# Moving and spreading VectorE's combination work over the slots of an expert loop

**Profiler page.** One profiled execution on the slowest core, in us unless ns is written; L12 is line 12 of the kernel. 1 busy time (PEld: TensorE's weight loads), 2 busy tenths in 40 slices (PEclk: granted clock), 3 DMA queues, 4 the chain that ended last, 5 costly groups with the idle time before them and its releaser, 6 DMA issues. The chain is left out here.

```text
span 1000.4 us, 25610 instructions
## 1 busy us (share of the span) xinstructions
PE 870.7 (87%) x7463; PEld 711.9 (71%) x7463; DVE 805.0 (80%) x2271; ACT 720.2 (72%) x1759; POOL 614.2 (61%) x813
## 2 busy tenths in 40 slices
PE   2469999999999999999999998983299999999990
PEld 1347777777776776776777775652199999999990
DVE  2558898899999999999998987867356678887795
ACT  4666888888888887888888565563167688778673
POOL 9100354445676676676867776577346688778774
PEclk9577999999999999999999999995599999999995
DMA  2034454354464454454344454406323444555533
GB/s 58 28 99 125 102 147 107 106 127 97 113 148 106 116 140 111 122 148 111 99 139 119 120 137 132 119 24 152 92 72 100 120 136 134 158 161 146 144 108 95
DMA packets 137336, 115.51 MB, mean 115 GB/s; under 512 B 17633, under 2 KB 125797, under 8 KB 137201
## 3 DMA queue, kind: packets, MB, share of 16 engines
q1 hardware_dynamic: 127984, 96.42, 37.2%
q0 software_dynamic: 8640, 16.93, 5.3%
q10 hardware_dynamic: 576, 0.53, 0.2%
HBM read 61.12 MB, written 52.58 MB: 114 GB/s over the span
## 5 line engine op out<-in xcount | busy, mean ns | idle before, releaser
L603 POOL TENSOR_SCALAR_AFFINE_SELECT b_PT<-b_PT 128x256 f32<-128x256 f32 (+1 forms) x384 | 194.2, 521 | 181.6 <-ACT b_PT L800 178.0
L1123 DVE TENSOR_REDUCE b_m_neg<-b_ps_m 128x2 f32<-128x512 f32 (+1 forms) x384 | 256.5, 681 | 41.0 <-PE b_ps_m L1550 22.3
L800 ACT ACTIVATE b_PT<-b_ps_s 128x512 f32<-128x512 f32 x384 | 223.9, 598 | 55.7 <-PE b_ps_s L1526 27.6
L1956 POOL DMA_INDIRECT results<-e_Y,e_X x142 | 166.2, 1170 | 79.0 <-DVE e_Y L2044 47.0
L643 POOL DMA_INDIRECT slots<-c_pay,b_pos x128 | 131.0, 1023 | 43.6 <-issue 31.0
L2005 ACT ACTIVATE e_h<-e_ps,e_bb 128x256 f32<-128x256 f32 x284 | 112.2, 474 | 56.6 <-PE e_ps L2139 56.3
L2147 PE MATMUL e_ps_y<-c_w,e_h 128*128 x1136 | 140.2, 277 | 0.0
L2147 PEld LDWEIGHTS e_ps_y<-c_w,e_h 128*128 128x128 f32 x1136 | 134.2, 194 | 0.1
L1550 PE MATMUL b_ps_m<-c_QK 128*128 128x256 f32 x512 | 120.8, 325 | 0.0
L1529 PE MATMUL b_ps_s<-c_QK 128*128 128x512 f32 x256 | 117.2, 468 | 1.0 <-ACT b_PT L800 0.9
L1543 PE MATMUL b_ps_m<-c_QK 128*128 128x128 f32 x512 | 97.2, 314 | 0.0
(11 more groups left out here) (230 smaller groups left out, 2125.6 us busy)
## 6 DMA issues: line engine op xcount, KB each, us to landing
c_QK<-qk_scr SPq DMA_DIRECT2D x128, 192.0 KB
qk_scr<-b_qk_hi SPq DMA_DIRECT2D x64, 256.0 KB, 2.7
e_X<-slots SPq DMA_DIRECT2D x71, 130.0 KB, 2.2
qk_scr<-b_qk_lo SPq DMA_DIRECT2D x32, 256.0 KB, 2.9
f_G<-results SPq DMA_DIRECT2D x32, 256.0 KB, 3.3
a_X<-in_L_attn_x_dram SPq DMA_DIRECT2D x16, 256.0 KB, 6.6
x<-a_X SPq DMA_DIRECT2D x16, 256.0 KB
b_X<-x SPq DMA_DIRECT2D x32, 128.0 KB, 5.6
```

The source lines that it names most:

```text
L603: nc.gpsimd.affine_select(out=tri, in_=tri, compare_op=ALU.is_ge, fill=0.0, base=0, pattern=[[0, tri.shape[1]], [1, P]], channel_multiplie ...
L800: nc.scalar.activation(PT[:, g % 2, q % 3], ps_s[:, q % 2], ACT.Exp, scale=HD ** -0.5).then_inc(s_e, 1)
L1123: nc.vector.tensor_reduce(out, scores, AX.X, ALU.max, negate=True).then_inc(s_red, 1)
L1956: nc.gpsimd.indirect_dma_start(dram["results"][:, :], bass.IndirectOffsetOnAxis(X[:, j % NB_X, u, D:D + 1].bitcast(u32), 0), Y[:, n, u, :] ...
```

**Old kernel.**

| what | value |
|---|---|
| median of 3 runs | 1004.47 us (1002.09 to 1006.2) |
| profiled execution, its time and its span | 1002.16 us, 1000.4 us |
| TensorE, VectorE, ScalarE, GpSimd busy in the span | 87%, 80%, 72%, 61% |
| mean granted TensorE clock | 0.937 |
| `residual`, `sums`, `gain`, `last`, mean of one (VectorE, 128x512) | 670, 690, 683, 692 ns |
| `stats`, `means`, mean of one of four (VectorE) | 278, 156 ns |
| `norm`, mean of one of four (ScalarE) | 491 ns |
| `root`, its two operations (GpSimd) | 532, 1097 ns |
| one of the two scatters of a slot (GpSimd) | 1170 ns |
| VectorE's slot work: w1 copy, bias copy, low part, bias, weighting (two) | 695, 242, 423, 415, 2 x 343 ns |

**Reference program.**

```python
h = layernorm(x + o, g1, b1)
probs = softmax(h @ wg); topv, topi = top_k(probs, 2); topv = topv / topv.sum(-1)
h1 = gelu(einsum('bsd,edf->ebsf', h, w1) + bb1)
y = einsum('ebsf,efd->ebsd', h1, w2) + bb2
moe = einsum('ebsd,bse->bsd', y, w)            # w: topv at the two chosen experts
return x1 + layernorm(h + moe, g2, b2)         # x1: the residual stream
```

**Patch.** x1 + b2 (`residual`) is computed in slots 5 to 20, one piece a slot, and its loads of x1 are issued in SyncE's turns 8 to 23 with four semaphores in place of two. The loads of the results are issued in turn `REACH` + 8 (or behind the store that frees the buffer), no longer at `SUM_AT` + 4. The steps of a piece are set further apart. The last 512 tokens become two pieces of 256 tokens each, and every step takes the width of its piece. `norm` signals once a piece. The sums now stand at 21, 24, 29, 32, 37, 40, 45, 48, 51, 57, 60, 63, 66, 71, 76, 86 and 96.

```diff
-REACH = [2 * (LAST[BATCH_OF[2 * g + 1]] + 1) + E - 1 for g in range(NTILE // 4)]
+PARCELS = [(t, 4) for t in range(0, NTILE - 4, 4)] + [(NTILE - 4, 2), (NTILE - 2, 2)]
+REACH = [2 * (LAST[BATCH_OF[(t + n - 1) // 2]] + 1) + E - 1 for t, n in PARCELS]
...
-    for g in range(GROUPS):
-        soonest = REACH[g] + 5
+    for g in range(len(PARCELS)):
+        soonest = REACH[g] + 6
         if at:
-            soonest = max(soonest, at[-1] + (3 if at[-1] < SLOTS else 8))
+            soonest = max(soonest, at[-1] + 3)
         at.append(soonest)
+    for g in range(len(PARCELS)):
+        if at[g] >= SLOTS - 2:
+            at[g] = SLOTS
+            if at[g - 1] >= SLOTS:
+                at[g] = at[g - 1] + (5 if PARCELS[g][1] == 4 else 10)
     return at
...
-LOAD_AT = [max(REACH[g] + NB_X, SUM_AT[g] + 4) for g in range(GROUPS)]
 STATS_AT = [c + 1 for c in SUM_AT]
 MEANS_AT = [c + 2 for c in SUM_AT]
 ROOT_AT = [c + 2 for c in SUM_AT]
 SHIFT_AT = [c + 4 for c in SUM_AT]
 NORM_AT = [c + 5 for c in SUM_AT]
-GAIN_AT = [c + 7 for c in SUM_AT]
-XB_AT = [min(c - 1, SLOTS - 3 + g - 14) for g, c in enumerate(SUM_AT)]
-LAST_AT = [c + 7 for c in SUM_AT]
-STORE_AT = [c + 14 for c in SUM_AT]
+GAIN_AT = [c + 8 for c in SUM_AT]
+LAST_AT = [c + 9 for c in SUM_AT]
+STORE_AT = [c + 16 for c in SUM_AT]
+LOAD_AT = [max(REACH[g] + NB_X, STORE_AT[g - NB_G] + 1 if g >= NB_G else 0) for g in range(len(PARCELS))]
...
-                if s >= NB_X and s % 4 == 0 and (s - NB_X) // 4 < GROUPS:
-                    residual((s - NB_X) // 4)
-                for g in range(GROUPS):
+                if NB_X <= s < NB_X + GROUPS:
+                    residual(s - NB_X)
+                for g in range(len(PARCELS)):
...
             def sums(g):
-                n = g % NB_G
+                n, w = g % NB_G, PARCELS[g][1]
                 dve.wait_ge(s_res[n], 32 * (g // NB_G) + 32)
-                nc.vector.tensor_tensor(G[:, n, 0], G[:, n, 0], G[:, n, 1], ALU.add).then_inc(s_sum, 1)
+                nc.vector.tensor_tensor(G[:, n, 0, 0:w], G[:, n, 0, 0:w], G[:, n, 1, 0:w], ALU.add).then_inc(s_sum, 1)
...
-                for g in range(GROUPS):
-                    if XB_AT[g] == s:
-                        residual(g)
+            def pieces(s):
+                if 5 <= s < 5 + GROUPS:
+                    residual(s - 5)
+                for g in range(len(PARCELS)):
                     if SUM_AT[g] == s:
                         sums(g)
...
```

More of the change, by code:

```diff
@@ L1875, in run_experts @@
         s_out = [sem(f"e_out{k}") for k in range(NB_E)]
-        s_x1 = [sem(f"e_x1{k}") for k in range(2)]
+        s_x1 = [sem(f"e_x1{k}") for k in range(4)]
         s_xb = sem("e_xb")
@@ L1915, in residual @@
             def residual(g):
-                wait(sync, s_x1[g % 2], 16 * (g // 2))
-                sync.dma_start(kept["x1"][:, 4 * g:4 * g + 4, :], x1_t[:, 4 * g:4 * g + 4, :]).then_inc(s_x1[g % 2], 16)
+                wait(sync, s_x1[g % 4], 16 * (g // 4))
+                sync.dma_start(kept["x1"][:, 4 * g:4 * g + 4, :], x1_t[:, 4 * g:4 * g + 4, :]).then_inc(s_x1[g % 4], 16)
             def results(g):
-                n = g % NB_G
+                n, (t, w) = g % NB_G, PARCELS[g]
                 last = REACH[g] - 1
@@ L1925, in results @@
                 for k in range(TOPK):
-                    sync.dma_start(G[:, n, k], r_t[:, k, 4 * g:4 * g + 4, :]).then_inc(s_res[n], 16)
+                    sync.dma_start(G[:, n, k, 0:w], r_t[:, k, t:t + w, :]).then_inc(s_res[n], 16)
             def store(g):
-                n = g % NB_G
+                n, (t, w) = g % NB_G, PARCELS[g]
                 sync.wait_ge(s_last, g + 1)
-                sync.dma_start(out_t[:, 4 * g:4 * g + 4, :], G[:, n, 1]).then_inc(s_store[n], 16)
+                sync.dma_start(out_t[:, t:t + w, :], G[:, n, 1, 0:w]).then_inc(s_store[n], 16)
             for s in range(END + 8):
@@ L1943, in _ @@
             for k in range(NB_G):
-                sync.wait_ge(s_store[k], 16 * len(range(k, GROUPS, NB_G)))
+                sync.wait_ge(s_store[k], 16 * len(range(k, len(PARCELS), NB_G)))
         @block.gpsimd
@@ L1959, in root @@
             def root(g):
-                m = g % 2
+                m, w = g % 2, PARCELS[g][1]
                 pool.wait_ge(s_mv, g + 1)
-                wait(pool, s_norm, 4 * (g - 1))
-                nc.gpsimd.tensor_scalar(var[:, m], mv[:, m, :, 1], LN_EPS, None, ALU.add).then_inc(s_var, 1)
+                wait(pool, s_norm, g - 1)
+                nc.gpsimd.tensor_scalar(var[:, m, 0:w], mv[:, m, 0:w, 1], LN_EPS, None, ALU.add).then_inc(s_var, 1)
                 pool.wait_ge(s_var, g + 1)
-                nc.gpsimd.tensor_tensor(rstd[:, m], var[:, m], power[:, :], ALU.pow).then_inc(s_rstd, 1)
+                nc.gpsimd.tensor_tensor(rstd[:, m, 0:w], var[:, m, 0:w], power[:, 0:w], ALU.pow).then_inc(s_rstd, 1)
             for s in range(END):
-                for g in range(GROUPS):
+                for g in range(len(PARCELS)):
                     if ROOT_AT[g] == s:
@@ L1994, in norm @@
                 for t in ts:
-                    nc.scalar.activation(G[:, n, 1, t, :], G[:, n, 0, t, :], ACT.Identity, bias=shift[:, m, t:t + 1],
-                                         scale=rstd[:, m, t:t + 1]).then_inc(s_norm, 1)
+                    last = nc.scalar.activation(G[:, n, 1, t, :], G[:, n, 0, t, :], ACT.Identity, bias=shift[:, m, t:t + 1],
+                                                scale=rstd[:, m, t:t + 1])
+                if ts[-1] == PARCELS[g][1] - 1:
+                    last.then_inc(s_norm, 1)
             for s in range(END):
@@ L2008, in _ @@
                     gated(s)
-                for g in range(GROUPS):
+                for g in range(len(PARCELS)):
                     if NORM_AT[g] == s:
                         norm(g, (0, 1))
-                    if NORM_AT[g] + 1 == s:
+                    if NORM_AT[g] + 1 == s and PARCELS[g][1] == 4:
                         norm(g, (2, 3))
@@ L2047, in sums @@
             def sums(g):
-                n = g % NB_G
+                n, w = g % NB_G, PARCELS[g][1]
                 dve.wait_ge(s_res[n], 32 * (g // NB_G) + 32)
-                nc.vector.tensor_tensor(G[:, n, 0], G[:, n, 0], G[:, n, 1], ALU.add).then_inc(s_sum, 1)
+                nc.vector.tensor_tensor(G[:, n, 0, 0:w], G[:, n, 0, 0:w], G[:, n, 1, 0:w], ALU.add).then_inc(s_sum, 1)
             def stats(g):
-                m, n = g % 2, g % NB_G
+                m, n, w = g % 2, g % NB_G, PARCELS[g][1]
                 dve.wait_ge(s_sum, g + 1)
                 wait(dve, s_mv, g - 1)
-                for t in range(4):
+                for t in range(w):
                     last = nc.vector.bn_stats(st[:, m, t, :], G[:, n, 0, t, :])
@@ L2068, in shifts @@
             def shifts(g):
-                m = g % 2
+                m, w = g % 2, PARCELS[g][1]
                 dve.wait_ge(s_rstd, g + 1)
-                wait(dve, s_norm, 4 * (g - 1))
-                nc.vector.scalar_tensor_tensor(out=shift[:, m], in0=mv[:, m, :, 0], scalar=-1.0, in1=rstd[:, m],
+                wait(dve, s_norm, g - 1)
+                nc.vector.scalar_tensor_tensor(out=shift[:, m, 0:w], in0=mv[:, m, 0:w, 0], scalar=-1.0, in1=rstd[:, m, 0:w],
                                                op0=ALU.mult, op1=ALU.mult).then_inc(s_sh, 1)
@@ L2076, in residual @@
                 row = kept["x1"][:, 4 * g:4 * g + 4, :]
-                dve.wait_ge(s_x1[g % 2], 16 * (g // 2) + 16)
+                dve.wait_ge(s_x1[g % 4], 16 * (g // 4) + 16)
                 nc.vector.tensor_tensor(row, row, kept["b_b"][:, :, :].to_broadcast([P, 4, D]), ALU.add).then_inc(s_xb, 1)
             def gain(g):
-                n = g % NB_G
-                dve.wait_ge(s_norm, 4 * g + 4)
-                nc.vector.tensor_tensor(G[:, n, 0], G[:, n, 1], kept["g_b"][:, :, :].to_broadcast([P, 4, D]), ALU.mult).then_inc(s_gain, 1)
+                n, w = g % NB_G, PARCELS[g][1]
+                dve.wait_ge(s_norm, g + 1)
+                nc.vector.tensor_tensor(G[:, n, 0, 0:w], G[:, n, 1, 0:w], kept["g_b"][:, :, :].to_broadcast([P, w, D]), ALU.mult).then_inc(s_gain, 1)
             def last(g):
-                n = g % NB_G
+                n, (t, w) = g % NB_G, PARCELS[g]
                 dve.wait_ge(s_gain, g + 1)
[L2088 to L2092, removed]
-                    weights(s)
-                    low(s)
-                if s < SLOTS:
-                    biased(s)
-                if s + 1 < SLOTS:
-                    weights(s + 1)
[L2099 to L2102, removed]
-                    if XB_AT[g] == s:
-                        residual(g)
+                dve.wait_ge(s_xb, t // 4 + 1)
+                nc.vector.tensor_tensor(G[:, n, 1, 0:w], G[:, n, 0, 0:w], kept["x1"][:, t:t + w, :], ALU.add).then_inc(s_last, 1)
+            def pieces(s):
+                if 5 <= s < 5 + GROUPS:
+                    residual(s - 5)
```

(13 more changed lines are left out.)

**Outcome.** Change in run time: -0.72%.

The changed kernel takes 996.67 us (median of 5 runs, 993.88 to 997.2), the one before 1003.15 us (median of 5, 1001.07 to 1006.2); the ratio is 0.9928, with a 95% interval of 0.9906 to 0.995. The profiled execution took 997.2 us, its span is 995.4 us.

A forecast was written before the change was run, and what follows sets the result against it. TensorE was taken to bound the slots as long as VectorE keeps up. The sum was 1004.5 us before, minus 6.5 in the slots, plus 3.4 in the tail: about 1001 us, range 994 to 1007.

The forecast's parts named there:

- 6.5 us won in the slots: Expert slots: of 7 us for matmuls missing from 880 to 960 us, 6.5 come back, with little lost before 880.
- 3.4 us lost in the tail: Tail: 19.7 us of VectorE work behind the last scatter against 14.6, less 1.7 us won; net cost 3.4 us.
- two causes in the slots: Late slots: VectorE stalls from 13.3 us of load waits and from GAIN and LAST sharing a slot; the change removes both.
- the win ahead of it: Tail: piece 13's square root comes behind the last scatter, no longer ahead of it; 1.7 us won.
- The cause of the longer tail: Tail: VectorE's order runs a root, piece 14, both half pieces one after the other and the last store, 19.7 us.
- The way to slower: Slots 5 to 20: x1 loads land late, VectorE waits, nothing is won; 1008 us with the longer tail; slower had 0.08.
- A smaller reading: Slots after the change: no slot's share of VectorE's work on pieces is over 1.4 us.

**Why the prediction was right, and which steps missed.**

The prediction was 1001 us (994 to 1007), made of 6.5 us won in the slots (the 71 expert steps, from about 720 us on) and 3.4 us lost in the tail (what follows the last w2 matmul). The measured time is 996.67 us: faster, as forecast, and inside the range, but by 6.5 us between the medians where the sum had about 3, and by more than 0.5%, which had been given a chance of 0.37, against 0.55 for a change within 0.5%.

The two profiles account for 5.0 of the 6.5 us: 8.5 won in the slots, 4.5 lost in the tail, and 1.0 ahead of the slots, where the change does nothing. The other 1.5 us are the spread of the executions: the profiled one lay 1.0 us under its median before, and 0.5 us over it after. In 24 later runs the kernel before took 1001.83 us, against which the win is 5.2 us. The two terms of the sum missed in opposite directions, by 2.0 us in the slots and 1.1 us in the tail; that they partly cancel is luck.

**The main cause is that the loads of the expert results were issued too late, and that VectorE, which works in order, stood still for them.** Before, VectorE waited 13.3 us ahead of the sums (the additions of the two loaded results of a piece); after, not at all, and the slots took 247.9 instead of 256.4 us. With only the loads issued earlier, by one to five turns of SyncE, and everything else as before, that wait was 0.3 us, the kernel took 994.87 us against 1001.83 (ratio 0.9942, 0.9924 to 0.996), and its slots 248.3 us: 8.1 of the 8.5 us. Without the first ten slots, in which no sum stands and whose time differs between executions, it is 7.3 of 9.0 us. The chain of waits of the kernel before shows how one late load feeds on itself (start, us, what):

```profile
921.36 3.93 DMA f_G<-results
...
927.41 0.53 DVE e_Y L2044 x2
...
938.12 0.55 POOL results L1956
...
939.53 4.87 DMA results<-e_Y,e_X
...
945.14 0.37 SPq L1926
...
945.56 3.72 DMA f_G<-results
...
949.30 0.06 DVE f_G L2050
...
951.23 0.18 DVE e_x_lo L2029
951.46 0.39 PE e_ps L2137
```

SyncE stood at a row load that wants an earlier scatter landed (4.87 us from its start on GpSimd, which had run one scatter after another ahead of it), and only then issued the results' load behind it in its order. VectorE sat for 4.0 us, until 949.3 us, and the w1 copy and the low part for TensorE's next slot stood behind that sum. And the chain comes from the load before that one: it landed at 925.3 us with VectorE waiting, the results of the slot were written at 927.41, their scatters came late on GpSimd, and so the next load was later still.

**Step that missed: two causes in the slots.** The prediction put the stall to the late loads and to VectorE's heavy slots (`gain` and `last` together, additions of x1 + b2 late: 4.7 us of work in a 3.4 us slot). With early loads the heavy slots cost little: with both left in place the slots from the eleventh on took 208.1 us, against 206.3 in the changed kernel. These 1.8 us are ten slots longer by 0.05 to 0.25 us each, every one of them close behind a slot that holds `gain` and `last` together. With the additions alone put back it was 206.6 us, and 996.9 us in all. In the kernel with early loads alone VectorE still waits 51.3 us for ScalarE's copy of the next rows, behind ScalarE's gelu and TensorE's work on the slot before, so that most of a heavy slot can be made up in lighter ones.

Beside late loads the heavy slots matter more. With the loads of the first 13 pieces late again, the changed kernel took 997.84 us. With the additions put back as well it took 1000.23 us, and with `gain` and `last` together instead 1001.42 us. These two are near the time before, but their tails are about 4 us longer. An estimate of what each measure won ahead of the tail is the median time less the tail of the one profile: about 8 us for the early loads alone, 7.5 for the steps set further apart and the early additions together, 5.5 for the steps set further apart alone, 3.5 for the early additions alone, and 9.5 for all three. So early loads are one cure and the lightened slots together another, and their gains do not add.

**Term of the sum that was mis-sized: 6.5 us for the slots, 8.5 measured.** The prediction counted the matmuls missing from 880 us on, 7 us, and took part of it, for all of the slots. The kernel before also stalled ahead of that (columns: start:end, length, then busy us and instructions of TensorE's matmuls, its weight loads, VectorE, ScalarE and GpSimd, TensorE's granted clock, DMA share, GB/s):

```profile
800.00:840.00 40.00, 40.00 (x349) 39.83 (x348) 33.57 (x110) 31.26 (x89) 32.92 (x28) 1.00 0.51 146
840.00:880.00 40.00, 39.27 (x341) 38.90 (x340) 31.79 (x100) 32.35 (x94) 31.83 (x30) 1.00 0.48 139
...
952.20:955.40 3.20, 3.20 (x17) 3.20 (x17) 3.17 (x11) 2.85 (x8) 2.40 (x2) 0.50 0.39 106
```

Where full speed has 352, 349 and 341 are 14 matmuls or 1.6 us. The last row is the granted clock just after TensorE's longest stop in these slots, 2.5 us up to 951.46 us: 0.50, the lower of its two levels (1.2 and not 2.4 GHz). A slot's 16 w2 matmuls took 2.66 us there and 1.95 us in the slot before. After the change, 351 or 352 matmuls ran in each 40 us from 760 to 960 us at 1.00.

**The tail was right in kind: 4.5 us longer, with 3.4 forecast.** Behind the last scatter 19.9 us were measured and 19.7 forecast, the first of the two last pieces, of 256 tokens each, 4.28 us from its sum to the next sum and 4.3 forecast. Mis-sized was the win ahead of it. Taking one piece's square root from in front of the last scatter was to win 1.7 us; from the last w2 matmul to the end of the last scatter it is 7.6 us after and 8.4 before, 0.8 won. GpSimd's rows show why: four scatters and the square root started behind the last w2 matmul before, five scatters after. GpSimd was further behind, with a queue that had formed behind the square root of piece 12, and ran the last six scatters from 967.47 to 975.50 us with never more than 0.31 us between two.

**The cause of the longer tail was named rightly.** The prediction said that VectorE's order runs the last pieces one behind the other. With each of these two half pieces set 5 turns behind the piece before it, in place of 10, so that its sum stands ahead of `last` of that piece, the tail fell from 27.5 to 23.6 us, and the time to 992.35 us.

**The way to slower did not come.** It was that VectorE in slots 5 to 20 waits for early x1 loads. No such wait is in VectorE's list after, and TensorE was busy 40.00 of 40 us from 760 to 800 us. A smaller reading was wrong without harm: no slot was to hold over 1.4 us of VectorE's work on the pieces, and one held 1.54 us, from 840.57 us on; TensorE ran 351 matmuls from 840 to 880 us all the same.

**What to carry to other kernels.**

Issue a load when its data are there, not at a fixed distance from its use: where one engine's order holds both a waiting operation and what feeds the bottleneck, a late load stops both, and where the stopped engine also writes what a later load waits for, that load comes later still. Before spreading work, ask whether the engine has slack to make up a heavy step. Two measures against one stall need not add, so time each alone, and compare the part of the kernel that it is meant for: a longer tail can hide what the slots won. In a tail where only order counts, let the next piece's first steps stand between the last steps of the piece before.

**What the runs showed of the hardware.**

One indirect scatter of 128 rows of 512 bytes kept GpSimd 1.0 to 1.9 us (1.17 in the mean before), mostly with 0.3 us between two. The two of a slot are thus about 2.9 us of its 3.44, and the square root of a piece is another 1.6: GpSimd was busy 32 of 40 us late in the slots, and the scatters queued behind a square root. The time from a scatter's start on GpSimd to its landing was not constant: in the chain of the kernel before, the last scatter took 2.60 us, others 2.27 and 4.87 us. The Trainium skill, page "DMA: Bandwidth & Descriptors", section "Anatomy of one DMA — SWDGE (gpsimd) path", puts a DMA issued by GpSimd at a fixed part of about 2.0 us and its bytes at 436 GB/s on top, which gives an estimate of 2.15 us for these 64 KB; the 2.27 and 2.60 us are near it, the 4.87 us are more than twice as much, and there the measurement decides. What made that one slow stays open.

The square root as a power on GpSimd (`root`'s second operation) took 1.04 us for 4 columns and 0.71 us for 2: half the width saved a third. That is about 0.2 us of what a half piece cost beyond half of a whole one (4.3 us, and 6.8 us for the last whole piece before); the rest stays open.
